# A post-norm transformer layer on one core: the query, key and value projection moved into the attention block

## The diff under test

The block `project` is gone. Its work becomes 48 units in `attention`: for each chunk, two units of queries and two of keys (a 128 x 512 tile each, for two groups of heads) and two of values. The 16 units with the queries and keys of groups 0 and 1 come first; the other 32 stand between the ring's entries, one after every fourth, in a run of entries that are now all due before the first step. That run is as long as 36 steps ahead needs. ScalarE reads each unit out of PSUM twice (values: once), GpSimd takes the difference or adds the bias, SyncE stores it to DRAM. SyncE loads keys and values of group 0 back as soon as their stores have landed; ScalarE's queue loads the queries. The rows in DRAM now hold position rows and parts together, so that a load takes two transfers for each half instead of three or four. The buffers of the projection are ones that the attention uses later. The diff is cut to its core; the deleted functions `load_constants` and `project` can be seen above.

```diff
-            late.append((len(ring) + 4, NT * g + tb))
+            late.append((len(ring) + 8, NT * g + tb))
...
+        score_blocks += 4 * min(SUB, SUB * (tb + 1) - s)
+        if n == 0:
+            due.append(next(q for q in range(len(ring)) if sum(map(size, range(q + 1))) > score_blocks + 4 * SUB * AHEAD))
...
-        score_blocks += 4 * min(SUB, SUB * (tb + 1) - s)
...
+    first_units = [("qk", t, m) for t in range(NT) for m in (0, 2)]
+    units = first_units + [("v", t, half) for t in range(NT) for half in range(2)] + [
+        ("qk", t, m) for t in range(NT) for m in (1, 3)]
...
+    unit_after = {UNIT_EVERY * (i - len(first_units) + 1) - 1: i for i in range(len(first_units), UNITS)}
...
+        x_at = [probs[:, 2 * t:2 * t + 2] for t in range(PSLOTS // 2)] + [
+            w_stage[:, b].rearrange("p (k t) -> p k t", t=TB) for b in range(2)]
+        w_qkv = [home[:].rearrange("p a t -> p (a t)")[:, 0:3 * C] for home in (shared.yT, shared.sums)]
+        full = seen_bits[:].bitcast(F32).rearrange("p (b t) -> p b t", t=TB)
...
+        parts = [shared.w_early[:, b].rearrange("p (c t) -> p c t", t=TB) for b in range(4)]
...
+        def load_q(queue, g, c):
...
+                src = rows_of[0, g, half, c]
+                queue.dma_start(Qs[at:at + ALIBI + 2 * D, c].bitcast(F32), src[0:ALIBI + 2 * D]).then_inc(q_loaded[c], DMA)
+                queue.dma_start(Qs[at + ALIBI + 2 * D:at + QK_ROWS, c].bitcast(F32), src[ALIBI:ALIBI + D]
+                                ).then_inc(q_loaded[c], DMA)
...
+                at = HALF * half
+                src = rows_of[1, g, half, c]
+                sp.dma_start(Ks[at:at + ALIBI + D, g % 2, c].bitcast(F32), src[0:ALIBI + D]).then_inc(k_loaded[g % 2][c], DMA)
+                sp.dma_start(Ks[at + ALIBI + D:at + ROWS, g % 2, c].bitcast(F32), src[ALIBI:ALIBI + 2 * D + ONES]
+                             ).then_inc(k_loaded[g % 2][c], DMA)
...
+            x_src = dram["xT"].rearrange("(k p) (n t) -> n p k t", p=P, t=TB)
+            part_dst = dram["qk_rows"][:, :, ALIBI:ALIBI + 2 * D].rearrange("a (b j) (c d) (n t) -> a b n c j d t",
+                                                                           j=P // D, d=D, t=TB)
+            for k in range(KC):
+                sp.dma_start(w_qkv[k], dram["w_attn"][k * P:(k + 1) * P]).then_inc(w_loaded, DMA)
+            sp.dma_start(x_at[0], x_src[0]).then_inc(x_loaded[0], DMA)
...
+            for t in range(1, NT):
+                sp.dma_start(x_at[t], x_src[t]).then_inc(x_loaded[t], DMA)
+
+            def store_unit(i):
+
+                kind, t, which = units[i]
+                sp.wait_ge(unit_ready, i + 1)
+                if kind == "qk":
+                    for c in range(2):
+                        sp.dma_start(part_dst[which // 2, which % 2, t, c], parts[place[i] % 4][:, c]
+                                     ).then_inc(parts_stored[place[i] % 4], DMA)
+                else:
+                    at = SUB * t + 2 * which
+                    sp.dma_start(dram["v_ones"][:, at:at + 2], v_sb[place[i] % 2].rearrange("p s h x d -> p s (h x d)")
+                                 ).then_inc(v_stored[place[i] % 2], DMA)
...
+            for i in range(len(first_units)):
...
+                store_unit(i)
+                if m == 2 and t >= 1:
...
+                    stored(sp, i - 2)
+                    load_k(sp, 0, t - 1)
+            stored(sp, len(first_units) - 1)
+            load_k(sp, 0, NT - 1)
+            for i in range(len(first_units), UNITS):
+                kind, t, half = units[i]
+                store_unit(i)
+                if kind == "v" and half == 1 and t >= 1:
+                    for b in range(2):
+                        sp.wait_ge(v_stored[b], DMA * t)
...
+            def unit(i):
+
+                kind, t, which = units[i]
+                out = psum[:, RINGS + i % SLOTS]
+                if i >= SLOTS:
+                    pe.wait_ge(unit_read, i - SLOTS + 1)
+                if kind == "qk":
+                    for k in range(KC):
+                        mm = nc.tensor.matmul(out, w_qkv[k][:, which * P:(which + 1) * P], x_at[t][:, k],
+                                              start=k == 0, stop=k == KC - 1)
+                else:
+                    for s in range(2):
+                        at = (2 * which + s) * P
+                        for k in range(KC):
+                            mm = nc.tensor.matmul(out[:, s * C:(s + 1) * C], x_at[t][:, k, at:at + P], w_qkv[k][:, 2 * C:3 * C],
+                                                  start=k == 0, stop=k == KC - 1)
+                mm.then_inc(unit_done, 1)
...
+            pe.wait_ge(w_loaded, KC * DMA)
+            for i, (_, t, m) in enumerate(first_units):
+                if m == 0:
+                    pe.wait_ge(x_loaded[t], DMA)
+                unit(i)
+            pe.wait_ge(shared.const_loaded, CONST_DMAS * DMA)
...
-                maxima(due)
+                if n == 0:
+                    for r in due:
+                        ring_entry(r)
+                        if r in unit_after:
+                            unit(unit_after[r])
+                    pe.wait_ge(unit_read, UNITS)
+                else:
+                    maxima(due)
...
+            act.dma_start(qk_rows[0, :, 0:ALIBI], dram["alibi_q"]).then_inc(shared.alibi_copied, DMA)
+            act.dma_start(qk_rows[1, :, 0:ALIBI], dram["alibi_k"]).then_inc(shared.alibi_copied, DMA)
+            act.dma_start(qk_rows[1, :, ALIBI + 2 * D:], dram["alibi_k"][:, 2:4]).then_inc(shared.alibi_copied, DMA)
...
+            def read_unit(i):
...
+                act.wait_ge(unit_done, i + 1)
+                if kind == "qk":
+                    if p >= 2:
+                        act.wait_ge(unit_ready, 1 + max(q for q in range(i) if units[q][0] == "qk" and place[q] == p - 2))
+                    if p >= 4:
+                        act.wait_ge(parts_stored[p % 4], 2 * DMA * (p // 4))
+                    scale = SCALE if which < 2 else 1.0
+                    bias = b_qk_scaled[:, which:which + 1]
+                    nc.scalar.activation(full[:, p % 2], psum[:, RINGS + i % SLOTS], ACT.Identity, bias=bias, scale=scale)
+                    nc.scalar.activation(parts[p % 4][:, 0].bitcast(F32R), psum[:, RINGS + i % SLOTS], ACT.Identity,
+                                         bias=bias, scale=scale).then_inc(unit_read, 1)
+                else:
+                    if p >= 2:
+                        act.wait_ge(v_stored[p % 2], DMA * (p // 2))
+                    nc.scalar.activation(v_sb[p % 2][:, :, :, 0], psum[:, RINGS + i % SLOTS].rearrange("p (s h d) -> p s h d", s=2, d=D),
+                                         ACT.Copy).then_inc(unit_read, 1)
...
+            for i in range(UNITS):
+                kind, t, which = units[i]
+                read_unit(i)
...
+                    stored(act, i - 5)
+                    load_q(act, 0, i // 2 - 2)
...
+            def finish_unit(i):
...
+                pool.wait_ge(unit_read, i + 1)
+                if kind == "qk":
+                    nc.gpsimd.tensor_sub(parts[p % 4][:, 1].bitcast(F32R), full[:, p % 2], parts[p % 4][:, 0]).then_inc(unit_ready, 1)
+                else:
+                    for s in range(2):
+                        v = v_sb[p % 2][:, s, :, 0]
+                        add = nc.gpsimd.tensor_add(v, v, b_v.rearrange("p (h d) -> p h d", d=D))
+                    add.then_inc(unit_ready, 1)
...
+            for i in range(len(first_units)):
+                finish_unit(i)
...
+                        if r - 1 in unit_after:
+                            finish_unit(unit_after[r - 1])
...
 
```

More of the change, by code:

```diff
@@ L33 @@
 EPS = 1e-5
-Q_PART = (0, 0, 1)
-K_PART = (0, 1, 0)
+PARTS = 3
+ONES = 2
 ALIBI = 4
@@ L47 @@
 BEYOND_F32R = 0xFFF
+UNIT_EVERY = 4
+CONST_DMAS = 3
 EARLY_DMAS = 5
[L51 to L66, removed]
@@ L69 @@
[L69 to L193, removed]
-                        nc.vector.tensor_sub(parts[:, m, 1], full[:, m % 2], parts[:, m, 0].bitcast(F32)
-                                             ).then_inc(parts_ready, 1)
-                    dve.wait_ge(v_ready, 2 * i + u + 3)
-                    dve.wait_ge(v_stored[u], DMA * G * i + 1)
-                    for s in range(SUB):
-                        add = nc.vector.tensor_add(
-                            v_ones[:, u, s, :, :, 0, :].rearrange("p g j d -> p (g j) d"),
-                            v_psum[:, s // 2, s % 2, :].rearrange("p (h d) -> p h d", d=D),
-                            b_v[:].rearrange("p (h d) -> p h d", d=D))
-                    add.then_inc(v_sb_ready, 1)
-        @block.gpsimd
-        def _(pool):
-            x_src = dram["xT"].rearrange("(k p) (n t) -> n p k t", p=P, t=TB)
-            with pool.Fori(0, NT // 2) as i:
-                for u in range(2):
-                    pool.wait_ge(v_ready, 2 * i + u + 1)
-                    pool.sem_inc(waits_passed, 1)
```

(143 more changed lines are left out.)

## The program it belongs to

```python
qkv = x @ W_attn + b_attn
q, k, v = jnp.split(qkv, 3, axis=-1)          # then to 16 heads of 16
att = jnp.einsum('bhtd,bhsd->bhts', q, k) / jnp.sqrt(D)
att = att + alibi_causal_mask                 # slope_h * (s - t) for s <= t, -inf for s > t
att = jax.nn.softmax(att, axis=-1)
y = jnp.einsum('bhts,bhsd->bhtd', att, v)
```

## Where the time went without the edit

| What | Value |
| --- | --- |
| time, median of 3 runs (lowest to highest) | 2350.49 us (2350.07 to 2351.77) |
| profiled execution: its own time, its span | 2359.21 us, 2357.5 us |
| TensorE matmul busy | 2273.1 us (96%) |
| VectorE busy | 1731.9 us (73%) |
| ScalarE busy | 1447.1 us (61%) |
| GpSimd busy | 166.8 us (7%) |
| mean granted TensorE clock | 0.964 |
| maxima (reductions of the ring) | 1311.6 us in 2176 instructions |
| exponentials | 1117.1 us in 2304 instructions |
| DMA | 122.72 MB |

### Its profile

The page is one execution under the profiler, slowest core; times in us unless marked ns, Lnnn a source line. Parts: engine busy times, 40 slices in busy tenths (PEclk is TensorE's granted clock), DMA queues, the critical chain, the costliest instruction groups (busy, mean ns, idle before and its releaser), DMA issues. The chain is left out here.

```text
span 2357.5 us, 37012 instructions
## 1 busy us (share of the span) xinstructions
PE 2273.1 (96%) x13794; PEld 1269.8 (54%) x13794; DVE 1731.9 (73%) x2903; ACT 1447.1 (61%) x2820; POOL 166.8 (7%) x293
## 2 busy tenths in 40 slices
PE   7699999999999999999999999997999999999998
PEld 4354444444444444444444444433888888888886
DVE  3389999999999998899989899963543643643642
ACT  3326666677777877777877787885443443443442
POOL 0011000011000011100011100010000000000000
PEclk9859999999999998999999999998999999999999
DMA  7962000014500011100011300022100100100000
GB/s 250 314 161 64 13 13 13 2 31 138 145 20 20 19 41 54 38 20 20 19 36 47 146 6 6 6 88 109 36 10 27 36 9 27 36 9 27 9 9 10
DMA packets 76784, 122.72 MB, mean 52 GB/s; under 512 B 11920, under 2 KB 37264, under 8 KB 76448
## 3 DMA queue, kind: packets, MB, share of 16 engines
q1 hardware_dynamic: 68832, 107.66, 14.9%
q10 hardware_dynamic: 4608, 8.39, 0.9%
q0 software_dynamic: 3200, 4.75, 0.8%
HBM read 82.46 MB, written 50.40 MB: 56 GB/s over the span
## 5 line engine op out<-in xcount | busy, mean ns | idle before, releaser
L563 DVE TENSOR_REDUCE chunk_max<-psum 128x1 f32<-128x512 f32 (+3 forms) x2176 | 1311.6, 667 | 111.6 <-PE psum L445 56.3
L541 ACT ACTIVATE probs<-psum 128x512 f32<-128x512 f32 (+3 forms) x2304 | 1117.1, 600 | 392.0 <-PE psum L467 387.2
L467 PE MATMUL psum<-Qs,Ks 54*128 54x512 f32 (+3 forms) x2304 | 833.4, 450 | 1.3 <-ACT probs L541 0.3
L442 PE MATMUL psum<-Ks,Qs 52*128 52x512 f32 (+3 forms) x2304 | 784.1, 434 | 25.9 <-DMA Ks<-parts_dram 21.9
L467 PEld LDWEIGHTS psum<-Qs,Ks 54*128 54x128 f32 x2304 | 383.3, 190 | 591.6 <-ACT probs L541 553.1
L484 PE MATMUL y_psum<-probs,Vs 128*32 128x512 f32 (+3 forms) x4608 | 588.6, 584 | 9.0 <-POOL probs L618 7.3
L442 PEld LDWEIGHTS psum<-Ks,Qs 52*128 52x128 f32 x2304 | 392.7, 193 | 87.1 <-DVE chunk_max L563 49.4
L854 PE MATMUL hid_psum<-hid_hi,Ks 128*128 128x512 f32 x1024 | 406.5, 397 | 0.0
L854 PE MATMUL hid_psum<-hid_lo,Ks 128*128 128x512 f32 x1024 | 404.5, 395 | 0.0
L1002 DVE TENSOR_TENSOR hid_lo<-full_f,hid_hi 128x512 fp32r<-128x512 f32 x192 | 135.1, 703 | 270.4 <-ACT hid_hi L922 269.3
L920 ACT ACTIVATE full_f<-hid_psum,scales 128x512 f32<-128x512 f32 x128 | 88.1, 688 | 311.7 <-PE hid_psum L854 287.2
(11 more groups left out here) (65 smaller groups left out, 1014.0 us busy)
## 6 DMA issues: line engine op xcount, KB each, us to landing
parts_dram<-parts SPq DMA_DIRECT2D x32, 512.0 KB, 7.1
Qs<-parts_dram SPq DMA_DIRECT2D x192, 64.0 KB
Ks<-parts_dram SPq DMA_DIRECT2D x192, 64.0 KB, 2.5
v_ones_dram<-v_ones SPq DMA_DIRECT2D x32, 256.0 KB, 5.4
Vs<-v_ones_dram SPq DMA_DIRECT2D x32, 256.0 KB, 2.7
yT_dram<-acc ACTq DMA_DIRECT2D x32, 256.0 KB, 2.6
Ks<-ffn_w_copy_dram SPq DMA_DIRECT2D x16, 512.0 KB, 12.0
xT<-xT_dram POOLq DMA_DIRECT2D x8, 512.0 KB, 6.9
```

What stands on the lines that cost most here:

```text
L442: mm = nc.tensor.matmul(psum[:, r % RINGS, at:at + w], Qs[rows, tb, slot, u * P:(u + 1) * P], Ks[rows, g % 2, c, slot, 0:w], start=True, s ...
L467: nc.tensor.matmul(psum[:, bank[e], 0:TB - skip], Ks[rows, g % 2, s // SUB, slot, (s % SUB) * P:(s % SUB + 1) * P], Qs[rows, tb, slot, ski ...
L541: nc.scalar.activation(probs[:, e % PSLOTS, 0:TB - skip], psum[:, bank[e], 0:TB - skip], ACT.Exp).then_inc(exp_done, 1)
L563: nc.vector.reduce_max(chunk_max[:, tb, half, slots[0]:slots[-1] + 1, u, c], psum[:, r % RINGS].rearrange("p (s k) -> p s k", s=len(slots) ...
```

## Timing with the edit

| | before | changed |
| --- | --- | --- |
| median (lowest to highest), us | 2351.01 (2350.07 to 2351.77) | 2394.95 (2386.6 to 2402.82) |
| profiled execution, us | 2359.21 | 2387.91 |
| mean granted TensorE clock of that execution | 0.964 | 0.967 |

A forecast was written before the change was run, and what follows sets the result against it. TensorE was taken to bound the attention, so only its idle or slow time at the start counts: 58 us lost before, 28 (20 + 8) after, 30 saved, about 2 given back, giving 2322 us (2302 to 2346).

The forecast's parts named there:

- TensorE bounds the steady part, so only the start counts: From 700 to 800 us TensorE is busy 99.52 of 100 us; time is lost at the start, 58 us in all.
- The first units end at about 50 us: First 16 units, 29 us of query and key matmuls, start at about 10 us and stretch to about 50: 20 us lost.
- The due entries (those before the first step) run with both engines nearly full, 8 us lost: About 156 entries after the first units: VectorE 92 us, TensorE about 104 us, some 8 us more lost.
- The cold clock behind the barrier is gone: Between the old blocks, from 100 us: barrier and slow clock vanish, where some 46 of 80 us were lost.
- The strongest way to the other side: Store waits in first units drop the clock to 0.50; due entries' 104 us become about 200; chance of slower 0.09.
- the forecast's 28: Whole kernel: 30 us saved at the start, about 2 of them given back in the first steps.

## Looking back

### Why the prediction was wrong

The prediction was 2322 us (2302 to 2346), faster; the kernel took 2394.95 us, 1.0187 of before. The main cause of the outcome: with the new layout in DRAM the stores run on about 8 of the 16 DMA engines and the larger loads of keys on about 2 (some 200 and 50 GB/s while they run), and these few engines set the pace of the first units. Shown by removal: with the 34-row loads cut into 32 and 2 rows and the stores' rows running over 16 positions outermost, and nothing else altered (the mended kernel below), the kernel took 2334.39 us, 60 us less and 0.65% below the kernel before, which took 2354.77 us beside it. The first edit alone gave 2356.99 us, the second alone 2377.56 us.

- **TensorE bounds the steady part, so only the start counts.** Right on the loss, not on the whole time. From 700 to 800 us TensorE was busy 99.84 of 100 us in the changed kernel, 99.52 before, and the changed kernel was 99 exponentials behind at 260 us. But at 600 us it was only 46 behind: from 260 to 600 us the kernel before ran at a mean granted clock of 0.95, the changed one at 1.00 and the mended one at 0.99. By the clock alone that is up to 17 us of the 340 (an estimate from these figures, one profiled execution of each kernel). The forecast had put nothing there; why the clock was lower before was not tested.
- **The first units end at about 50 us.** This is the step that failed. The forecast allowed 20 us of lost time for stores and reloads, as if the DMA engines were one pool, and nothing for how a transfer's shape spreads it over them. The units of a chunk came 13.5 us apart, with the engines 0.44 busy from 40 to 80 us (145 GB/s, where the kernel before moved 344 GB/s), and the first ring entry started at 82.6 us: some 54 us lost beside 29 us of matmuls, instead of 20. With both shapes mended it was 55.4 us, the chunks about 6 us apart, the engines 0.89 busy: the step's size was nearly right for transfers spread over most engines. About 5 us of the rest is the first matmul, which waited 15 us for its input where the forecast had about 10.
- **The due entries (those before the first step) run with both engines nearly full, 8 us lost.** Wrong in the changed kernel, and mainly for the same reason: TensorE stood 5.9 us in a wait for the last units of queries and keys and 30.0 us in one wait for ScalarE, which waited for the first store of values. That store was issued at 122.48 us, behind the last loads of keys in SyncE's queue. With both shapes mended the waits were 8.9 us in all. The start of the ring 27 us earlier and these waits 27 us shorter make the 54 us between the two profiled executions (2387.91 and 2334.12 us). Moving only the loads of keys from SyncE's queue to ScalarE's cut the 30.0 us to 15.1 and the time to 2379.13 us, but left the first ring entry at 81.7 us. So that move gained some 16 us, with ScalarE now held by its own issues, while mending the shapes, with the order as it was, took away 60.
- **The cold clock behind the barrier is gone.** Right in part only. Before, the granted clock was 0.50, 0.50 and 0.67 in the three stretches from 120 to 180 us. In the changed kernel it fell to its lower level again where the units ended and ring entries stood alone: 0.50 from 220 to 250 us, and from 165 to 190 us in the mended one, shown below. With 0.73 and 0.70 in the 5 us on either side, that is about 15 us of work lost in the mended kernel. By its size it could make up the 8 us by which the mended kernel's saving (20 us) misses the forecast's 28, but no run took it away, and the gain from 260 to 600 us works the other way. That the mended kernel comes near the forecast is therefore partly luck. The 120 to 140 us stretch of the changed kernel, in and after the long idle wait, was at 0.50 as well.
- **The strongest way to the other side: stores hold up the first units, and the clock stays at 0.50 through the due entries, 2415 us.** Half of it came true, and the measured time came nearer to it than to the forecast. The stores did hold them up, but the clock was at 0.98 from 140 to 160 us, in the first stretch after TensorE was busy again at 135.8 us, and at 0.98 to 1.00 until the units ended. The loss was mainly time in which TensorE stood still, not the clock.

Left open: what makes the clock fall at the end of the units, why it was lower before from 260 to 600 us, and how much of the changed kernel's time the order in the queues costs by itself.

### What to carry to other kernels

When a change moves a tensor in DRAM to a new layout, look at the outermost dimension of each side of every transfer: 8 heads and 34 rows cost 60 us here, 16 and 32 + 2 did not, with the same bytes and more transfers. A low DMA share (0.44 here) beside engines that wait for DMA was the mark of few engines carrying the load, and so were issues of 2 to 3 us instead of 0.3 in the queue's timeline. Such an issue points at the engines' backlog and not at its own transfer: loads of 20 and of 34 rows took turns in being slow. Merging transfers to save issues can cost more than it saves: with one load of 34 rows the kernel was 38 us slower here than with two of 32 and 2.

### What the runs showed of the hardware

A DMA issue on SyncE took 0.32 us in the mended kernel, with the engines 0.89 busy, and up to 3.09 us for much the same transfer in the changed one; what stood behind it in SyncE's order waited that long. And TensorE's granted clock fell without any idle stretch of note: its longest wait from 140 to 190 us was 0.5 us. In the mended kernel, by stretch:

```profile
140.00:160.00 20.00, 19.23 (x57) 7.75 (x56) 18.31 (x31) 8.85 (x14) 9.49 (x8) 1.00 0.67 203
165.00:190.00 25.00, 24.54 (x97) 11.78 (x95) 18.40 (x33) 10.07 (x24) 4.10 (x8) 0.50 0.62 156
```

It was at 1.00 (2.4 GHz) with units between the entries, TensorE 19.23 of 20 us busy, and at 0.50 (1.2 GHz) with entries alone and then the first steps, TensorE 24.54 of 25 us busy. In this kernel a busy share near one was thus no pledge of the higher level.
